# Expert results weighted and scattered to two places per token, and only the last sum of each 16-node window stored

### What is the reference?

```python
# attention over edges, 8 heads
e = leaky_relu(a_s[:, src] + a_d[:, dst], 0.2)
ex = exp(e_h - segment_max(e_h, dst)[dst]); den = segment_sum(ex, dst)
out = segment_sum(h_h[src] * (ex / den[dst])[:, None], dst)
agg = sum over heads of softmax(gate_weights)[h] * out
x = x + ln_linear(agg + bias + xn) + linear_attention_mix(xn)
# experts on z = layernorm(x)
topk_vals, topk_idx = top_k(z @ gate_w + gate_b, 2)
topk_w = softmax(topk_vals)
expert_out = relu(z @ w1[e] + b1[e]) @ w2[e] + b2[e]
y = z + sum_k topk_w[k] * expert_out[topk_idx[k]]
x = x + (y - mean(y)) / sqrt(var(y) + 1e-5) * gamma + beta
```

### What does the change do?

In the edge stage only the last sum of each of the 196 windows is stored: SyncE walks through the windows, reads the number of the step that ends one and its place in the ring from a table, waits for that sum, and stores 128 KB. The other transfers of that queue (flags, maxima, mixed rows) are issued by ScalarE. VectorE no longer waits for stores before it overwrites a half of the ring; TensorE instead reads from a table how many stores must have landed, and waits for them before the first product of each half. The node stage loads a tile of sums with a plain DMA in place of a gather by row numbers. Each scattered row gets five more words: its place in the result array, a flag for the first expert, both gate values and the negated first. Each expert tile computes its rows' shares from these, multiplies its result, adds the row itself where it is the first expert's, and scatters the rows to two planes of the result array. The tail loads both planes plainly, GpSimd adds them, and statistics, scaling and the residual follow in groups of five tiles; the residual stays on the chip. The unused places at the end of each expert's last tile and 16 spare tiles are cleared with rows of zeros and five words of their own.

```diff
+        g_rows = dram("g_rows", (2 * NP + 2 * E * P, D))
+        xs_rows = dram("xs_rows", (SPARE + (E + 2) * P, XW))
+        agg_win = dram("agg_win", (NP // DW, P, D))
...
-                                dve.wait_ge(s_agg[k % VA], turns_of(k))
...
+                                if s % HG == 0 and n >= G:
+                                    at_sums = step_tab[0:1, g, G + 1:G + 3] if s else step_tab[0:1, g - 1, G + 3:G + 5]
+                                    stored = nc.values_load_multi_w_load_instructions(at_sums, engines=(mybir.EngineType.PE,), min_val=16, max_val=16 * (WINDOWS + 1))[1]
+                                    for c in range(2):
+                                        pe.wait_ge(s_agg[c], stored[c])
+                                        pe.sem_inc(s_gate, 1)
...
-                    def store(i):
-                        def stage(g):
-                            k = 2 * g + i
-                            for q in range(PARTS):
-                                wait(sp, acced, g, i * HG + (q + 1) * HP)
-                                sp.dma_start(agg_rows[k * HG + q * HP:k * HG + (q + 1) * HP, :, :].rearrange("s p f -> p s f"),
-                                             acc[:, k % VA, q * HP:(q + 1) * HP, 0:D]).then_inc(s_agg[k % VA], 16)
-                        return stage
...
+                    sums = acc[:, :, :, :].rearrange("p v s f -> p (v s) f")
+                    for w in range(WINDOWS - 4, -1, -4):
+                        ends = nc.values_load_multi_w_load_instructions(win_end[0:1, w:w + 4], engines=(mybir.EngineType.SP,), min_val=1, max_val=STEPS)[1]
+                        slots = nc.values_load_multi_w_load_instructions(win_slot[0:1, w:w + 4], engines=(mybir.EngineType.SP,), min_val=0, max_val=2 * HG - 1)[1]
+                        for i in range(3, -1, -1):
+                            n = WINDOWS - 1 - w - i
+                            sp.wait_ge(s_agg[n % 2], 16 * (n // 2 + 1))
+                            sp.wait_ge(acced.sem, ends[i])
+                            sp.sem_inc(s_gate, 1)
+                            sp.dma_start(agg_win[w + i, :, :], sums[:, ds(slots[i], 1), 0:D].rearrange("p c f -> p (c f)")).then_inc(s_agg[n % 2], 16)
...
-                    eng.dma_start(xs_rows[ds(first, P), :], zero[:, :]).then_inc(s_scat[0] if half == 2 else cleared, 16)
+                    eng.dma_start(xs_rows[ds(first, P), 0:D], zero[:, :]).then_inc(s_scat[0] if half == 2 else cleared, 16)
+                    eng.dma_start(xs_rows[ds(first, P), D:XW], fill_tail[:, e, :]).then_inc(s_scat[0] if half == 2 else cleared, 16)
...
+                    def sums_to(t, c):
+                        wait(sp, agg_in, t - 2)
+                        m = (WINDOWS * DW - (NT - 1) * P) if isinstance(t, int) and t == NT - 1 else P
+                        rows_of = row(agg_win.rearrange("w (d h) f -> (w d) (h f)", h=H), t)
+                        sp.dma_start(AG[0:m, c, :, :].rearrange("p h f -> p (h f)"), rows_of[0:m, :] if m < P else rows_of).then_inc(s_AG[c], 16)
+                    sums_to(0, 0)
...
+                    spare = xs_rows[SPARE:SPARE + E * P, :].rearrange("(i p) f -> p i f", p=P)
+                    sp.dma_start(spare[:, :, 0:D], zero[:, :].unsqueeze(1).to_broadcast([P, E, D])).then_inc(cleared, 16)
+                    sp.dma_start(spare[:, :, D:XW], fill_tail[:, E:2 * E, :]).then_inc(cleared, 16)
+                    sp.wait_ge(cleared, 32 * (E - len(range(2, E, 3)) + 1))
...
-                    line.do(dve.tensor_tensor(T[:, :, :, :], picks[:, :, 0:2 * E].rearrange("p t (k e) -> p t k e", k=2),
-                                              te[:, 2, :].unsqueeze(1).unsqueeze(1).to_broadcast([P, NT, 2, E]), ALU.mult))
-                    line.do(dve.tensor_reduce(sy[:, :, :], T[:, :, :, :], AX.X, ALU.add))
-                    line.do(dve.tensor_tensor(sy[:, :, :], sy[:, :, :], picks[:, :, 2 * E:2 * E + 2], ALU.add))
-                    line.do(dve.tensor_scalar(slot[:, :, :].rearrange("p k t -> p t k"), sy[:, :, :], float(SLOTS - 1), None, ALU.min))
...
+                    for c in range(2):
+                        sp.wait_ge(s_ye[c], 16 * (TILES // 2))
+                    for t in range(NT):
+                        m = LAST if t == NT - 1 else P
+                        sp.dma_start(g[0:m, t, :, :], g_rows[0:2 * NP, :].rearrange("(k t p) f -> t p k f", k=2, p=P)[t, 0:m, :, :]).then_inc(s_v[t // VG], 16)
+                    for t in range(NT):
                         wait(sp, o_in, t)
-                        sp.dma_start(row(out, t), o[:, c % 2, :]).then_inc(s_out[c % 2], 16)
-                    pipeline(sp, NT, [(2, store), (0, load)], VU, VU)
-                    for c in range(2):
-                        sp.wait_ge(s_out[c], 16 * len(range(c, NT, 2)))
+                        sp.dma_start(row(out, t), o[:, t, :]).then_inc(s_out, 16)
+                    sp.wait_ge(s_out, 16 * NT)
...
+                    def second_share(j, c, r):
+                        act.wait_ge(s_xe[c], (nth(c, r, XS) + 1) * 16)
+                        wait(act, yw_in, j - XS)
+                        act.sem_inc(s_gate, 1)
+                        act.activation(wt[:, c, 0:2], xe[:, c, D + 2:D + 4], ACT.Exp, bias=xe[:, c, D + 4:XW], accum_out=wt[:, c, 2:3]).then_inc(share_ex.sem, 1)
...
+                    def share_inverse(j, c, r):
+                        wait(dve, share_ex, j)
+                        dve.reciprocal(wt[:, c, 2:3], wt[:, c, 2:3]).then_inc(wt_in.sem, 1)
+
+                    def share(j, c, r):
+                        wait(dve, wt_in, j, 1)
+                        dve.sem_inc(s_gate, 1)
+                        dve.scalar_tensor_tensor(out=wt[:, c, 3:4], in0=wt[:, c, 1:2], scalar=xe[:, c, D + 1:D + 2], in1=wt[:, c, 2:3], op0=ALU.max, op1=ALU.mult).then_inc(wt_in.sem, 1)
+
+                    def weighted(j, c, r):
+                        wait(dve, ye_sb, j)
+                        wait(dve, own_y, j)
+                        wait(dve, wt_in, j)
                         if not isinstance(j, int) or j >= 2:
                             dve.wait_ge(s_ye[c % 2], nth(c, r, 2) * 16)
                         dve.sem_inc(s_gate, 1)
-                        dve.tensor_tensor(ye[:, c % 2, :], pY[c % 2][:, 0:D], b2[:, ds(e, 1), :].rearrange("p e n -> p (e n)"), ALU.add).then_inc(ye_sb.sem, 1)
-                    pipeline(dve, TILES, [(1, copy_x), (0, take_w1), (3, add_b2)], U, S3)
+                        dve.scalar_tensor_tensor(out=yw[:, c % 2, :], in0=ye[:, c % 2, :], scalar=wt[:, c, 3:4], in1=xe[:, c, 0:D], op0=ALU.mult, op1=ALU.add).then_inc(yw_in.sem, 1)
+                    pipeline(dve, TILES, [(1, copy_x), (2, share_inverse), (3, add_b2), (2, share), (0, take_w1), (3, weighted)], U, S3)
...
+                    for i in range(NT // VG + 1):
+                        if i < NT // VG:
+                            for t in range(i * VG, (i + 1) * VG):
+                                wait(dve, v_in, t)
+                                dve.bn_stats(sf[:, t, 0:6], g[:, t, 0, :]).then_inc(v_sum.sem, 1)
+                        if i:
+                            s = slice((i - 1) * VG, i * VG)
+                            wait(dve, v_sd, i - 1)
+                            dve.reciprocal(sf[:, s, 7], sf[:, s, 7]).then_inc(v_inv.sem, 1)
+                            for t in range(s.start, s.stop):
+                                dve.scalar_tensor_tensor(out=o[:, t, :], in0=g[:, t, 0, :], scalar=sf[:, t, 6:7], in1=gb[:, :], op0=ALU.subtract, op1=ALU.mult).then_inc(o_half.sem, 1)
+                        if i < NT // VG:
+                            for t in range(i * VG, (i + 1) * VG):
+                                wait(dve, v_sum, t)
+                                dve.bn_aggr(sf[:, t, 6:8], sf[:, t, 0:6]).then_inc(v_mom.sem, 1)
+                        if i:
+                            wait(dve, v_inv, i - 1)
+                            for t in range(s.start, s.stop):
+                                wait(dve, o_half, t)
+                                dve.scalar_tensor_tensor(out=o[:, t, :], in0=o[:, t, :], scalar=sf[:, t, 7:8], in1=tile(x2, t, 0, D), op0=ALU.mult, op1=ALU.add).then_inc(o_in.sem, 1)
...
+                    def with_own(j, c, r):
+                        wait(pool, xeT_ps, j)
                         pool.sem_inc(s_gate, 1)
-                        pool.dma_start(row(ys_rows, j), ye[:, c % 2, :]).then_inc(s_ye[c % 2], 16)
-                    pipeline(pool, TILES, [(0, store)], U, S3)
-                    for c in range(2):
-                        pool.wait_ge(s_ye[c], 16 * (TILES // 2))
-
+                        pool.tensor_scalar(xe[:, c, 0:D], xe[:, c, 0:D], xe[:, c, D + 1:D + 2], None, ALU.mult).then_inc(own_y.sem, 1)
+
+                    def to_token(j, c, r):
+                        wait(pool, yw_in, j)
+                        pool.sem_inc(s_gate, 1)
```

(133 more changed lines are left out.)

193 lines of the change are left out of this document (66 added, 127 removed).

### What does the profiler show before the change?

One profiled execution on the slowest core, in us unless ns is written; L12 is line 12 of the kernel. 1 busy time (PEld: TensorE's weight loads), 2 busy tenths in 40 slices (PEclk: granted clock), 3 DMA queues, 4 the chain that ended last, 5 costly groups with the idle time before them and its releaser, 6 DMA issues. The chain is left out here.

```text
span 1556.8 us, 30254 instructions
## 1 busy us (share of the span) xinstructions
PE 1181.1 (76%) x6192; PEld 956.0 (61%) x6193; DVE 998.2 (64%) x2854; ACT 497.6 (32%) x1969; POOL 707.7 (45%) x782
## 2 busy tenths in 40 slices
PE   5995566989888887766675399999992699999600
PEld 4664344666666665544453388888881699999500
DVE  6565345878877776755666468999965244444367
ACT  2552221333232232222221455565531122323200
POOL 1002666556666566666610256767663011111363
PEclk9997577999999999978988699999995799999855
DMA  5143565777777777766656843343413972222254
GB/s 186 45 92 100 111 186 169 235 228 237 236 225 232 222 223 217 220 191 205 207 161 158 258 137 117 134 148 129 143 62 101 343 257 71 71 70 71 67 163 142
DMA packets 219210, 255.68 MB, mean 164 GB/s; under 512 B 57205, under 2 KB 193016, under 8 KB 215640
## 3 DMA queue, kind: packets, MB, share of 16 engines
q1 hardware_dynamic: 177464, 140.79, 28.6%
q0 software_dynamic: 30992, 103.79, 22.6%
q10 hardware_dynamic: 10640, 9.86, 2.1%
HBM read 139.69 MB, written 114.67 MB: 163 GB/s over the span
## 5 line engine op out<-in xcount | busy, mean ns | idle before, releaser
L740 POOL DMA_INDIRECT rows<-node_rows,srcT x391 | 404.7, 1035 | 236.5 <-issue 117.8
L1053 PE MATMUL pO<-rows,pw 128*128 x1184 | 348.5, 422 | 56.8 <-DVE acc L836 37.3
L836 DVE SCALAR_TENSOR_TENSOR acc<-acc,rsc,pO 128x257 f32<-128x257 f32 x592 | 281.8, 476 | 114.2 <-PE pO L1053 53.8
L1053 PEld LDWEIGHTS pO<-rows,pw 128*128 128x128 f32 x1184 | 220.7, 206 | 115.3 <-issue 89.5
L1413 PE MATMUL pW_<-W_again,aT 128*128 128x256 f32 x800 | 181.6, 380 | 0.9 <-DVE res L1481 0.8
L1413 PEld LDWEIGHTS pW_<-W_again,aT 128*128 128x128 f32 x800 | 148.5, 191 | 20.0 <-DVE res L1481 1.7
L1859 POOL DMA_DIRECT2D ys_rows<-ye x64 | 34.7, 542 | 236.7 <-DVE ye L1810 232.7
L1775 PEld LDWEIGHTS pHe<-xeT,w1e 128*128 128x128 f32 x1024 | 127.5, 196 | 12.7 <-DVE w1e L1800 9.5
L1775 PE MATMUL pHe<-xeT,w1e 128*128 128x128 f32 x1024 | 128.3, 280 | 8.8 <-DVE xeT L1793 8.8
L1749 ACT ACTIVATE hT<-pHe,b 128x128 f32<-128x128 f32 x256 | 73.2, 368 | 191.4 <-PE pHe L1775 188.8
L1784 PE MATMUL pYe<-w,hT 128*128 x512 | 122.5, 383 | 1.0 <-issue 0.9
(11 more groups left out here) (332 smaller groups left out, 1941.9 us busy)
## 6 DMA issues: line engine op xcount, KB each, us to landing
agg_rows<-acc SPq DMA_DIRECT2D x296, 256.0 KB
w<-in_ffn_w SPq DMA_DIRECT2D x32, 512.0 KB, 5.7
xe<-xs_rows ACTq DMA_DIRECT2D x64, 128.0 KB, 2.0
ys_rows<-ye POOLq DMA_DIRECT2D x64, 128.0 KB, 2.0
rows<-node_rows,srcT POOLq DMA_INDIRECT x391
node_rows<-xna SPq DMA_DIRECT2D x25, 136.0 KB
xna<-in_x SPq DMA_DIRECT2D x5, 640.0 KB, 11.8
mix_rows<-hx SPq DMA_DIRECT2D x25, 128.0 KB
```

The lines of the kernel that those rows point to most:

```text
L740: pool.indirect_dma_start(rows[:, k % RING, :], None, node_rows[:, :], at_row(srcT[:, k:k + 1])).then_inc(s_rows[k % len(s_rows)], 16)
L836: dve.scalar_tensor_tensor(out=acc[:, k % VA, s % HG, 0:D + 1], in0=before, scalar=rsc[:, g % V2, s:s + 1], in1=pO[n % PB][:, 0:D + 1], op ...
L1053: pe.matmul(pO[n % PB][:, 0:D + 1], pw[:, s // HG, s % HG, :], rows[:, ds(at[s % 4], 1), 0:D + 1].rearrange("p c f -> p (c f)"), start=Tru ...
```

### How long did it take before?

| | |
|---|---|
| time, median of three runs | 1468.96 us (1468.91 to 1478.0) |
| profiled execution, span (no other time of it is recorded) | 1556.8 us |
| mean granted TensorE clock | 0.883 |
| busy: TensorE, VectorE, ScalarE, GpSimd | 1181.1, 998.2, 497.6, 707.7 us |
| moved by DMA | 255.68 MB in 219210 packets |
| stores of running sums | 296 of 256 KB |

### What did the forecast say?

TensorE was taken to have the least room in the edge steps and to bound the expert tiles. Plus 10 us for its loads and waits, plus 10 for clears and minus 35 in the tail gave minus 15: 1454 us, range 1418 to 1486.

### Faster or slower?

The kernel now needs 7.7% more time.

The changed kernel takes 1586.07 us (1579.25 to 1588.47) against 1470.14 us: a ratio of 1.0775 with an interval of 1.0744 to 1.0806, so 7.75% slower, outside the range that was given. Its profile spans 1583.4 us, as its timed executions do. The profile of before spans 1556.8 us where the timed executions take 1470 us, and no other time of that one execution is recorded. A second profile of the unchanged kernel spans 1467.4 us; of the 89.4 us between the two, 68.3 lie in the edge steps and 14.6 in the tail. The second one is what the stages are compared with from here on.

A forecast was written before the change was run, and what follows sets the result against it.

The forecast's parts named there:

- minus 35 in the tail: Tail: without the two weightings, 12.1 us each, and with plain loads, 87 us would become 52.
- plus 10 for the clears: Ahead of the expert tiles: about 6,100 more packets cost 15 us, of which VectorE's shorter index arithmetic hides a few.
- plus 10 for TensorE's new loads and waits: Edge steps: a register load and two waits before each of 72 half groups, about 18 us if exposed, 10 counted.
- The reason given for hiding 8 of the 18 us: Edge steps: TensorE runs up to four products ahead, so only 10 us of about 18 were counted.
- The strongest way to slower: Edge steps: TensorE's new waits wait for stores SyncE issues one window at a time, 0.7 us per half, 1495 us.
- The claim that less store traffic frees time that hardly anything waits for: Edge steps: storing some 52 MB less frees DMA time, but no store was found among what releases VectorE.
- The expert tiles: Expert tiles: stay bound by TensorE, 241.6 of 255 us; VectorE's third wide operation, near 0.48 us per tile, fits.

### Why was the prediction wrong?

The prediction was 1454 us, from minus 35 in the tail, plus 10 for the clears and plus 10 for TensorE's new loads and waits. The kernel takes 1586 us, and the main cause is what TensorE's sequencer, the part that loads registers, waits and issues, does between products in the edge steps: a new block before each half group, worth 82.9 us, and slower register loads, worth 89.5 us. The stages below are compared with a second profile of the unchanged kernel, which spans 1467.4 us as its timed runs do; the first, on which the prediction rests, spans 1556.8.

First, the step that failed was the price of the new block, a register load and two waits. It was put at a quarter of the 1 us that an existing gap lasts, 18 us in all, and 10 of it counted because TensorE runs up to four products ahead. Those gaps were not the loads alone: in the same stretch of the first profile 78 slot loads take 0.37 us each in the median, where 52 gaps of 1 us were counted. In the trace after, the block is 1.50 us in the median of 72 half groups, 112 us in all: a load of two words takes 0.55 us, the register arithmetic and bounds behind it about as much again, and the waits the rest. With the waits kept but the counts written as constants the kernel took 1503.1 us, 82.9 us less. The reason given for hiding 8 of the 18 us did not hold either: of the block's 112 us, 82.9 came back. Being four products ahead gave little room to an engine that is busy 489 of 585 us and stops twice in every group of 15 us.

Second, a term was missing. The change makes the rows of the step table 21 words long in place of 20 (`TAB = 21`, a line not among those shown ahead of the prediction), and the prediction put its cost at nothing. Then three of four rows begin off a multiple of 16 bytes from the first, and the load of four slots that TensorE makes 148 times takes 1.00 us in place of 0.33. With 24 words a row and nothing else changed the kernel took 1496.6 us, 89.5 less. The kernel before with 21 words took 1592.3 us, 8% more than with 20. A table of its own for ScalarE, whose load of sixteen words had grown from 1.0 to 3.7 us, left the time at 1573.8 us, 77.2 above the kernel with 24 words a row, where TensorE's loads are short too. So in the changed kernel the loss is on TensorE. The loads' own excess is 0.67 us 108 times, 72 us; with 24 words a row TensorE's matmuls in the edge steps also took 37.5 us less at a granted clock of 0.96 in place of 0.91. Why the clock falls was not tried by itself.

With both undone the kernel took 1439.6 us, 2% faster than before, and the edge steps 559.1 us in place of 692.4. The unchanged kernel's take 584.6, so beyond these two no net loss is left in the edge steps.

The page "Runtime: NRT & Kernel Launch" of the Trainium skill gives, in the section "Instruction fetch mechanics", about 200 ns for each register that a TENSOR_LOAD fills, and means loads out of HBM that the runtime makes. The loads here read SBUF. By that figure two words would be an estimated 0.4 us, four 0.8 and sixteen 3.2. The trace of the changed kernel lies 14 to 38% above it for the two words (0.55 us) and for rows that begin off a multiple of 16 bytes (1.00 us for four words, 3.66 for sixteen), and far below it for the other rows (0.33 and 1.03 us).

The strongest way to slower that was named, TensorE's waits really waiting for stores, at 1495 us and so beyond the range that was given, was the wrong mechanism. From the end of the bounds past both waits to the next load it is 0.36 us in the median and at most 0.52, so the stores had landed; and with all waits kept, at constant counts, and 24-word rows a group takes 15.0 us in the median, the same as before. A row of the profile's list of waits after, which puts 24.6 us of TensorE's idle time on stores that landed, names the event that came last by the records, while the sequencer was busy with its own block.

The claim that less store traffic frees time that hardly anything waits for was wrong to the other side. With both losses undone the edge steps are 25.5 us shorter than the 584.6 of the unchanged kernel. The difference lies late in the stage: of the 37 groups of 16 steps, numbers 28 to 33 take 20 to 23 us each in the second profile of before, and with both undone numbers 28 to 30 still take 14.3 to 14.4 and the next three 18 to 21. There ScalarE's copies wait for gathered rows. From 620 to 740 us of the second profile of before, and from 600 to 720 us with both undone:

```profile
ACT asb L922 <- POOLq L729: 52.5, 6, 12.1
```

```profile
ACT asb L931 <- POOLq L739: 28.8, 5, 9.4
```

GpSimd issues these gathers one behind another, and waits before each until the fourth one before it has landed. The last one goes out at 726.2 us in the second profile of before and at 701.3 with both undone, about the whole difference. In the two profiles, in the same order, GpSimd's idle time before the gathers:

```profile
L740 POOL DMA_INDIRECT rows<-node_rows,srcT x391 | 405.8, 1038 | 174.8 <-issue 78.6 <-PE pO L1053 67.5 <-DMA rows<-node_rows,srcT 27.3
```

```profile
L750 POOL DMA_INDIRECT rows<-node_rows,srcT x391 | 412.1, 1054 | 143.6 <-issue 79.9 <-PE pO L1088 52.6 <-DMA rows<-node_rows,srcT 10.6
```

It waits 16.7 us less for earlier gathers to land and 14.9 less for products. The prediction looked for stores among what VectorE waits for, and not at the gathers. That fewer stores let the gathers land sooner fits this, but no run changed the stores alone, and the packets of GpSimd's queue from 620 to 740 us of the one and from 600 to 720 us of the other take as long, 177 and 179 ns in the mean.

The clears were right: plus 10 forecast, 12.0 measured. In the trace after, the other clears have landed by 1246.7 us, the two transfers that clear the 16 spare tiles land at 1254.4 and 1256.1, and the loads of expert rows go out behind them at 1257.3.

The tail was right in direction and too large: minus 35 forecast, minus 22.3 measured. The prediction took 52 us from 87, and what was wrong is the 87. They begin 4.9 us behind the last matmul of the expert tiles in the first profile of before. From the same point the tail takes 72.2 us in the second profile, and 49.9 after the change, close to the 52.

The expert tiles were taken as unchanged and lengthened by 9.8 us, or 5.7 with both losses undone. VectorE has room as forecast (133.7 us busy of 261.1). TensorE is busy 4.0 us longer, at a granted clock of 0.95 in place of 0.97, and idles 5.8 us longer; 5.4 us of the idle time are two waits for expert rows, at 1298.8 and 1319.6 us. What delays these rows was not tried.

### What carries over to other kernels?

On the engine with the least room, count register loads, bounds and waits of its sequencer as work in series: 1.50 us a block, 72 times, took back more than the tail gave. When a table that engines read into registers changes its row length, look at where the rows begin; padding 21 words to 24 was worth 89.5 us here. Before a sum is built on a profile, hold its span against the timed runs: 1556.8 us against 1470 was a sign that its stretches could not be priced one for one, and 14.6 us of the excess lay in the tail that the sum was built on.

### What did the runs show of the hardware?

- A register load of four words takes 0.33 us where the rows are 80 or 96 bytes long and 1.00 us in three of four rows of 84 bytes. A load of sixteen takes 1.03 and 3.66 us. That a multiple of 16 bytes from the first row is what counts for these two sizes is read from these three row lengths; other starts were not tried.
- It is not so for two words. In the changed kernel the 72 loads of two counts begin at all four places that a word can have against a multiple of 16 bytes from the first row, 18 at each, and the medians are 0.53 us at a multiple, 0.55 at 4 bytes behind one, 0.54 at 8 and 0.55 at 12. One word takes 0.28 us. So a word costs about as much in these as in the slow loads, 0.23 to 0.28 us.
- In the kernel before with 21 words ScalarE's load of sixteen words takes 5.69 us in the median, in the changed kernel with the same rows 3.66 us. What makes the difference stays open.
- One profile of the kernel before was 87 us longer than its timed executions, the next agreed with them to 2 us. Its first three edge groups took 22 to 30 us each, where the second profile has 15 to 17.
